# DFT of the rows with the matrix held still and the rows moving, and the coefficients turned 8 rows at a time

## The edit

The DFT matrix is now the stationary operand (128x64) and the rows move, 4 rows x 128 latitudes = 512 columns in one matmul. Two groups share a PSUM bank, one on partitions 0 to 63 and one on 64 to 127. The result has the coefficient on the partitions, so ScalarE copies the bank to SBUF, four 128x128 transposes turn it back (two rows each), and VectorE copies the turned bank into `fourier`. ScalarE's pass over the rows is gone: VectorE multiplies the DFT matrix by the sample's scale once per sample, and the transform of the bias, computed once, is added in ScalarE's copy. The load ring has four groups and waits for `dft_done`; `fourier` has two buffers. TensorE's program is written so that the DFT of the next 8 rows stands ahead of the turn of the present 8.

```diff
--- before.py
+++ after.py
@@ -1031,20 +1031,28 @@
 
             with ExitStack() as scope:
                 sb, ps, sem = alloc(scope)
+                NR = 4
+                SETS = min(2, B)
                 legendre = sb("an_legendre", [L, MODES, P])
                 dft = sb("dft", [P, 2, RI_M])
                 quad = sb("quad", [P, 1])
                 analysis = sb("analysis", [P, MODES, L])
-                rows = [sb(f"an_rows{i}", [P, 2, RG * P]) for i in range(2)]
-                normed = [sb(f"an_normed{i}", [P, 2, RG * P]) for i in range(2)]
-                now = sb("an_now", [P, 2, 2])
-                fourier = sb("fourier", [P, P, RI_M])
+                rows = [sb(f"an_rows{i}", [P, 2, RG * P]) for i in range(NR)]
+                dft_now = [sb(f"dft_now{i}", [P, 2, RI_M]) for i in range(2)]
+                shift = sb("an_shift", [P, B])
+                shift_now = [sb(f"an_shift_now{i}", [P, 1]) for i in range(2)]
+                now = sb("an_now", [P, 2])
+                by_k = [sb(f"by_k{i}", [P, RG * P]) for i in range(2)]
+                fourier = [sb(f"fourier{i}", [P, P, RI_M]) for i in range(2)]
+                kbank = [ps(f"an_kbank{i}", [P, RG * P]) for i in range(2)]
                 fbank = [ps(f"fbank{i}", [P, 512]) for i in range(2)]
                 lbank = [ps(f"lbank{i}", [P, MODES // 2, L]) for i in range(2)]
-                names = "const_loaded now_ready normed_done dft_done fourier_done legendre_done spec_done pct_turned pct_ready".split()
+                names = """const_loaded shift_done shift_ready now_ready scaled dft_done by_k_done turned fourier_done legendre_done
+                    spec_done pct_turned pct_ready""".split()
                 S = {k: sem("an_" + k) for k in names}
-                rows_loaded = [sem(f"an_rows_loaded{i}") for i in range(2)]
+                rows_loaded = [sem(f"an_rows_loaded{i}") for i in range(NR)]
                 block = scope.enter_context(nc.Block(name="analysis"))
+                RING = 2
                 PAIRS = GPS // 2
 
                 @block.sync
@@ -1052,14 +1060,14 @@
                     sp.dma_start(dft[:], c_dft).then_inc(S["const_loaded"], 16)
                     sp.dma_start(quad[:], quad_w.rearrange("(t a) -> t a", a=1)).then_inc(S["const_loaded"], 16)
                     sp.dma_start(legendre[:], pct[0:L, 0:MODES, :]).then_inc(S["const_loaded"], 16)
-                    for i in range(2):
+                    for i in range(NR):
                         sp.dma_start(rows[i][:].rearrange("p h k -> p (h k)"), x1_groups[:, i, :]) \
                             .then_inc(rows_loaded[i], 16)
-                    with sp.Fori(0, NG // 2 - 1) as t:
-                        for i in range(2):
-                            sp.wait_ge(S["normed_done"], t * 4 + 2 * i + 2)
+                    with sp.Fori(0, NG // NR - 1) as t:
+                        for i in range(NR):
+                            sp.wait_ge(S["dft_done"], t * NR + i + 1)
                             sp.dma_start(rows[i][:].rearrange("p h k -> p (h k)"),
-                                         x1_groups[:, bass.ds(t * 2 + 2 + i, 1), :].rearrange("p a k -> p (a k)")).then_inc(rows_loaded[i], 16)
+                                         x1_groups[:, bass.ds(t * NR + NR + i, 1), :].rearrange("p a k -> p (a k)")).then_inc(rows_loaded[i], 16)
 
                 @block.tensor
                 def _(pe):
@@ -1071,32 +1079,57 @@
                         mm = nc.tensor.transpose(fbank[0][:, k * L:(k + 1) * L], legendre[:, m, :], mat("eye")[0:L, 0:L])
                         if k == MODES // 2 - 1:
                             mm.then_inc(S["pct_turned"], 1)
+                    for g in range(2):
+                        for h in range(2):
+                            mm = nc.tensor.matmul(kbank[1][g * RI_M:(g + 1) * RI_M, 0:B], dft[:, h, :], gn_bias[:, :, h],
+                                                  start=(h == 0), stop=(h == 1))
+                    mm.then_inc(S["shift_done"], 1)
                     pe.wait_ge(S["pct_ready"], 2)
 
-                    def fourier_of(i, t):
-                        pe.wait_ge(S["normed_done"], t * 4 + 2 * i + 2)
-                        pe.wait_ge(S["fourier_done"], t * 2)
+                    def dft_of(t, i, s):
+                        u = t * 2 + i
+                        pe.wait_ge(S["by_k_done"], u + RING - 1)
+                        for g in range(2):
+                            pe.wait_ge(rows_loaded[2 * i + g], t * 16 + 16)
+                            for h in range(2):
+                                mm = nc.tensor.matmul(kbank[i][g * RI_M:(g + 1) * RI_M, :], dft_now[s][:, h, :], rows[2 * i + g][:, h, :],
+                                                      start=(h == 0), stop=(h == 1))
+                            mm.then_inc(S["dft_done"], 1)
+
+                    def turn(t, i):
+                        u = t * 2 + i
+                        pe.wait_ge(S["by_k_done"], u + RING + 1)
+                        pe.wait_ge(S["fourier_done"], u + RING - 1)
                         for r in range(RG):
-                            for h in range(2):
-                                mm = nc.tensor.matmul(fbank[i][:, r * RI_M:(r + 1) * RI_M], normed[i][:, h, r * P:(r + 1) * P],
-                                                      dft[:, h, :], start=(h == 0), stop=(h == 1), skip_group_check=True)
-                        mm.then_inc(S["dft_done"], 1)
-
-                    with pe.Fori(0, B) as b:
-                        with pe.Fori(0, PAIRS) as j:
-                            t = b * PAIRS + j
-                            fourier_of(0, t)
-                            fourier_of(1, t)
-
-                        pe.wait_ge(S["fourier_done"], (b + 1) * GPS)
-                        for k in range(4):
-                            ri, mh = k // 2, k % 2
-                            pe.wait_ge(S["spec_done"], b * 4 + (0, 0, 1, 2)[k])
-                            for m in range(MODES // 2):
-                                mode = mh * (MODES // 2) + m
-                                mm = nc.tensor.matmul(lbank[k % 2][:, m, :], fourier[:, :, ri * MODES + mode],
-                                                      analysis[:, mode, :], start=True, stop=True)
-                            mm.then_inc(S["legendre_done"], 1)
+                            mm = nc.tensor.transpose(fbank[i][:, r * P:(r + 1) * P], by_k[i][:, r * P:(r + 1) * P], mat("eye"))
+                        mm.then_inc(S["turned"], 1)
+
+                    with pe.Fori(0, B // SETS) as bb:
+                        for s in range(SETS):
+                            b = bb * SETS + s
+                            first = b * (PAIRS // 2)
+                            pe.wait_ge(S["scaled"], b * 2 + 2)
+                            dft_of(first, 0, s)
+                            with pe.Fori(0, PAIRS // 2 - 1) as j:
+                                t = first + j
+                                dft_of(t, 1, s)
+                                turn(t, 0)
+                                dft_of(t + 1, 0, s)
+                                turn(t, 1)
+                            last = first + (PAIRS // 2 - 1)
+                            dft_of(last, 1, s)
+                            turn(last, 0)
+                            turn(last, 1)
+
+                            pe.wait_ge(S["fourier_done"], (b + 1) * PAIRS + RING)
+                            for k in range(4):
+                                ri, mh = k // 2, k % 2
+                                pe.wait_ge(S["spec_done"], b * 4 + (0, 0, 1, 2)[k])
+                                for m in range(MODES // 2):
+                                    mode = mh * (MODES // 2) + m
+                                    mm = nc.tensor.matmul(lbank[k % 2][:, m, :], fourier[s][:, :, ri * MODES + mode],
+                                                          analysis[:, mode, :], start=True, stop=True)
+                                mm.then_inc(S["legendre_done"], 1)
 
                 @block.scalar
                 def _(act):
@@ -1106,39 +1139,51 @@
                         nc.scalar.activation(analysis[:, m * (MODES // 2):(m + 1) * (MODES // 2), :],
                                              fbank[0][:].rearrange("p (m l) -> p m l", l=L), ACT.Copy, scale=quad[:, 0:1]) \
                             .then_inc(S["pct_ready"], 1)
-                    with act.Fori(0, B) as b:
-                        with act.Fori(0, PAIRS) as j:
-                            t = b * PAIRS + j
-                            act.wait_ge(S["now_ready"], b * 2 + 2)
-                            for i in range(2):
-                                act.wait_ge(rows_loaded[i], t * 16 + 16)
-                                act.wait_ge(S["dft_done"], t * 2)
-                                for h in range(2):
-                                    nc.scalar.activation(normed[i][:, h, :], rows[i][:, h], ACT.Identity,
```

(63 more changed lines are left out.)

## The computation

```python
x = x + _L0_conv_ref(_gn(x), ...)
v = _gn(x)                                        # one mean and variance per sample and group
xf = jnp.fft.rfft(v, axis=-1) * (2.0 * jnp.pi / nlon)
x_spec = jnp.einsum('lmt,bctm->bclm', pct * w, xf)        # only l < 32, m < 32 are used
out_block = jnp.einsum('bilm,iolm->bolm', x_spec[:, :, :32, :32], wc[:, :, :32, :32])
xf_out = jnp.einsum('lmt,bclm->bctm', pct, out_spec)      # out_spec: out_block, else zero
x = x + jnp.fft.irfft(xf_out, n=nlon, axis=-1) * nlon
```

## Where the time went without the edit

| | before |
|---|---|
| median of 3 runs | 19,002.92 us (19,001.92 to 19,003.64) |
| profiled execution's own time | 19,009.84 us |
| its span | 19,008.0 us |
| mean granted TensorE clock | 0.92 |
| PE busy | 17,786.7 us (94%) |
| PEld (weight loads) busy | 15,303.5 us (81%) |
| DVE busy | 15,228.4 us (80%) |
| ACT busy | 7,711.3 us (41%) |
| POOL busy | 6,747.1 us (35%) |
| first and last start of a DFT matmul | 15,376.4 us and 16,708.3 us |

### One profiled run, no edit

One profiled execution on the slowest core, in us unless ns is written; L12 is line 12 of the kernel. 1 busy time (PEld: TensorE's weight loads), 2 busy tenths in 40 slices (PEclk: granted clock), 3 DMA queues, 4 the chain that ended last, 5 costly groups with the idle time before them and its releaser, 6 DMA issues. The chain is left out here.

```text
span 19008.0 us, 370546 instructions
## 1 busy us (share of the span) xinstructions
PE 17786.7 (94%) x124807; PEld 15303.5 (81%) x125834; DVE 15228.4 (80%) x20080; ACT 7711.3 (41%) x14158; POOL 6747.1 (35%) x3601
## 2 busy tenths in 40 slices
PE   6799999999999999999999999999999988877788
PEld 5688888888888888888888888888888878877766
DVE  7899999999999999999999999999999931100033
ACT  0344444444444444444444444444444432200033
POOL 0344444444444444444444444444444410000011
PEclk9899999999999999999999999999999965555589
DMA  8000000000000001000000000000000023344367
GB/s 291 29 31 31 33 33 31 32 34 31 31 32 34 31 31 35 31 31 32 34 31 31 32 34 31 32 34 31 31 32 34 31 82 96 97 117 112 114 249 275
DMA packets 894534, 1149.54 MB, mean 60 GB/s; under 512 B 38000, under 2 KB 762992, under 8 KB 894192
## 3 DMA queue, kind: packets, MB, share of 16 engines
q1 hardware_dynamic: 857648, 1015.01, 16.4%
q0 software_dynamic: 36864, 134.23, 1.7%
HBM read 880.66 MB, written 268.44 MB: 60 GB/s over the span
## 5 line engine op out<-in xcount | busy, mean ns | idle before, releaser
L493 POOL TENSOR_TENSOR prod_old<-prod_old,co_src 128x512 f32<-128x512 f32 x1537 | 2173.0, 1414 | 3598.3 <-DVE minus_dab L582 2303.6
L886 PE MATMUL cbank<-conv_w,convin 128*128 128x128 f32 x24720 | 3093.7, 275 | 53.9
L886 PEld LDWEIGHTS cbank<-conv_w,convin 128*128 128x128 f32 x24720 | 3003.4, 192 | 38.7 <-issue 0.7
L924 PE MATMUL sum_bank<-mats,prod_c 128*128 128x128 f32 x20504 | 2686.6, 274 | 119.2 <-DVE prod_c L579 119.2
L924 PE MATMUL sum_bank<-mats,prod_w 128*128 128x128 f32 x20504 | 2686.3, 274 | 17.2
L579 DVE TENSOR_TENSOR prod_c<-co_cross,h_bank 128x1020 f32<-128x1020 f32 (+1 forms) x4100 | 2625.8, 681 | 0.0
L804 ACT COPY h_turned<-sum_bank 128x512 f32<-128x512 f32 x2051 | 1200.8, 585 | 3351.4 <-PE sum_bank L924 3351.4
L924 PEld LDWEIGHTS sum_bank<-mats,prod_c 128*128 128x128 f32 x20504 | 2296.6, 141 | 240.3 <-DVE prod_c L579 240.1
L579 DVE TENSOR_TENSOR prod_w<-co_cross,h_bank 128x1024 f32<-128x1024 f32 x2050 | 2483.3, 1211 | 0.0
L924 PEld LDWEIGHTS sum_bank<-mats,prod_w 128*128 128x128 f32 x20504 | 2295.4, 141 | 137.9 <-DVE prod_w L579 137.9
L493 POOL TENSOR_TENSOR s<-x,norm_scale 128x1536 f32<-128x1536 f32 x258 | 889.9, 3449 | 2442.1 <-ACT f L737 1883.9
(11 more groups left out here) (153 smaller groups left out, 30794.7 us busy)
## 6 DMA issues: line engine op xcount, KB each, us to landing
x<-in_x SPq DMA_DIRECT2D x515, 512.0 KB, 4.2
stat_rows<-in_x SPq DMA_DIRECT2D x256, 512.0 KB, 4.9
x_scratch<-x_tile SPq DMA_DIRECT2D x256, 512.0 KB, 2.6
an_rows<-x_scratch SPq DMA_DIRECT2D x256, 512.0 KB, 3.8
wl<-in_L_conv_weights SPq DMA_DIRECT2D x16, 8192.0 KB, 55.7
sy_rows<-x_scratch SPq DMA_DIRECT2D x256, 512.0 KB, 6.1
y<-sy_out POOLq DMA_DIRECT2D x256, 512.0 KB, 6.8
x<-in_x SPq DMA_DIRECT2D x518, 128.0 KB, 3.7
```

The source lines that it names most:

```text
L493: nc.gpsimd.tensor_tensor(out, a, b, op).then_inc(done, 1)
L886: mm = nc.tensor.matmul(cbank[:, :, :, g4 * CB:(g4 + 1) * CB], convin[:, g, dx:dx + P], conv_w[:, g, dx], start=False, stop=(g4 == NB_ // ...
L924: mm = nc.tensor.matmul(bank[:, h, r], tile[:, r, h * HALF:(h + 1) * HALF], mat(through), is_transpose=True, start=(start and h == 0 and r ...
```

## Forecast, written ahead of the run

TensorE was taken to bound the analysis stage: DFT and turns 486, Legendre 215 and draining 32 us replace 1359 us, 626 us less, partly given back at low clock. Predicted 18,400 us, range 18,310 to 18,720.

## On the chip

The edit saved 3.5% of the run time.

The changed kernel takes 18,336.27 us (median of 4 runs, 18,334.31 to 18,347.82) beside 19,003.28 us of the kernel before in the same comparison: 667 us less, ratio 0.965, 95% interval 0.9633 to 0.9666. The forecast was 18,400 us with a range of 18,310 to 18,720.

The account below looks back on a forecast made before the run.

Parts of the forecast that it names:

- full clock outside the Legendre products: Analysis stage after the change: TensorE granted full clock for DFT and turns, given 70 to 75%.
- the new operand streams nearly always: Ground for full clock: the new stationary operand fills half the columns but streams nearly always, and turns fill all.
- The normalising pass: Analysis stage: TensorE no longer waits for ScalarE's pass over the rows, 119.0 us in the profiled window of 67 pairs.
- The cost of the new DFT: Analysis stage at full clock: 3.25 + 0.55 = 3.8 us for 8 rows, 128 x 3.8 = 486 us.
- the sum that put the 8 records one after the other: DFT of 8 rows: 8 records of 512 columns at about 406 ns each at full clock, 3.25 us.
- the loads, taken as sufficient: Row loads in the analysis stage: at the first stage's 310 GB/s, 1 MB takes 3.4 us, which allows the 3.8 us.
- four turns: Turning the DFT result of 8 rows: 128-column turns at 138 ns near full clock, 0.55 us.
- 215 us for the Legendre products: Analysis stage: Legendre products stay at about 215 us after the change; 224 us was the figure from the profile before.
- draining around them: Around the Legendre products: perhaps 4 us a sample, 32 us in all.
- time at low clock: After each Legendre part: low clock gives back part of the 626 us; no separate size stated.
- a clock that stays at 0.50: Analysis stage: 8 rows cost 6.5 + 1.1 = 7.6 us, kernel only to about 18,840 us; no separate chance stated.
- the likely case: Analysis stage: 1359 - (486 + 215 + 32) = 626 us less, given back in part by time at low clock.

## Afterwards

### Why the prediction was right, and where terms of it were off

**The main cause is the clock.** Before the change the whole analysis stage ran at a granted clock of 0.50 (1.2 GHz), and each DFT record cost 221 ns; after it the DFT and turns run at 1.00. With the moving columns of the old kernel doubled, and nothing else changed, the clock in the DFT rose from 0.50 to 1.00, a record fell from 221 to 126 ns, and the kernel from 18,998.91 to 18,610.45 us: 388 of the change's 667 us. In that run the 128-column records started 213 ns apart while the clock was still at 0.50, as the 64-column ones had, and 112 ns apart at 1.00, so the gain is the clock's and the added columns were free. In the changed kernel itself the clock was never taken back to 0.50, so its share there was not measured. The forecast of full clock outside the Legendre products, given 70 to 75%, came true. Its ground, that the new operand streams nearly always, is not what separates the cases. What TensorE did in each: 64-column records at 0.50, even when busy 46.12 of 50 us with the normalising pass left out; 128-column records with a 1.69 us gap in every 5.53 us at 1.00; 512-column records on 64 array columns, with the turns, at 1.00. The share of time that TensorE was busy does not sort these cases. The Trainium skill, page "TensorE: Matmul & The Clock Gate", section "What's actually happening", states that the array runs at 1.2 or 2.4 GHz, and that the lower is the default, which activity releases; the traces agree with the two levels (0.50 and 1.00), and show besides that an engine busy for 92% of a window can stay at the lower.

**The normalising pass: right in kind, smaller alone.** The prediction took as gone all waiting of TensorE for ScalarE's pass over the rows, 1.78 us for 8 rows, 228 us in all. Leaving the pass out of the old kernel gave 149 us (18,849.63 us), as a wait of 0.65 us for VectorE's copies came up behind it. Both parts together, doubled columns and no pass, gave 541 us (18,458.57 us), the sum of the two. The remaining 126 us of the 667 go with the swap of the operands and the second `fourier` buffer, which were not taken apart.

**The cost of the new DFT: two errors that cancelled.** The prediction had TensorE as the bound at 3.8 us for 8 rows, and the loads just below, 3.4 us. Measured was 3.7 us, but for another reason, so that this term came out right was luck. The 64 coefficients of one group fill half the array's columns and those of the other group the other half, and their matmuls run side by side: when the changed kernel loaded only its first four groups and used them for all rows, 8 records took 1.94 us and 8 rows 2.46 us, and the records of the two groups started in pairs, 13 ns apart. With both groups then put on the same half, the records started one by one, 8 of them took 3.65 us, and the kernel rose from 18,205.33 to 18,422.35 us. So TensorE alone would need 2.46 us, and the loads set the pace, at the cost of 127 us against rows loaded once. The step that failed is the sum that put the 8 records one after the other (3.25 us, where 1.94 us was measured), and with it the naming of the bound; the loads, taken as sufficient, were the limit, at 291 GB/s or 3.6 us for 8 rows and not the 3.4 us taken from the first stage. Whether a deeper ring than four groups would bring the rows sooner is open: the DMA engines were busy 85 to 88% of the time here, and 96% at the first stage's 310 GB/s. Two sizes in the sum were a little low besides. A record of 512 columns costs about 430 ns when alone and not 406, which was the mean of a group with some records at full clock in it (at 0.50 its 256-column records start 427 ns apart). And four turns add 0.59 us and not 0.55. The Trainium skill, same page, section "Part 3: Packing small matmuls — row/col tiling", states that matmuls whose outputs start at different partition groups fall on different column groups and overlap, and gives 2.38 times for three of 32 columns; the factor here is 3.65 / 1.94 = 1.9 for two of 64.

**Fewer instructions were not it.** The matmuls of the changed kernel cut into four of 128 columns, 32 records for 8 rows as before the change, took 18,374.09 us: still 625 us less than before, and the clock in the DFT still 1.00. The loads hide part of what the cut in number is worth: the 32 small records take TensorE 3.33 us for 8 rows, the 8 large ones 1.94 us when the rows are there.

**Legendre and the ends.** The prediction gave 215 us for the Legendre products and 32 us for draining around them. The products took 223.9 us, as before the change; no reason had been given for the 9 us less. The clock plays no part in it: in the changed kernel about a tenth of the records still run at 1.00 and the rest at 0.50, and they start 217 ns apart at both. The drains were cheap: 7.9 us of waiting for the last copies over 8 samples, and about 4 us at less than full clock at each start.

**The sum.** Predicted for the stage after: 733 us; measured from the first turn of the Legendre table to the last product: 705 us, from 1368 us. The kernel came out 64 us below the forecast of 18,400 us: 733 - 705 = 28 us are the stage after, 1368 - 1359 = 9 us the stage before, 18,400 - (19,003 - 626) = 23 us are what the forecast had set aside for time at low clock, and 667 - 663 = 4 us lie outside the stage. The 18,840 us named for a clock that stays at 0.50 leave out the 32 us of draining and the 9 us less for Legendre that the likely case counts; with these it would be 18,864 us.

### What to carry to other kernels

When a stage of matmuls shows a granted clock of 0.50, read its time as two factors, the records and the clock, and try at once what longer moving streams do, even useless ones: twice the columns for the same stationary loads cost nothing and took 388 us off here. Not every record gains from the clock: the 32-column Legendre records started 217 ns apart at 0.50 and at 1.00. When a stationary operand is 64 columns wide, put two independent products on the two halves of the output partitions: 1.94 against 3.65 us for 8 records. The second product must be ready when the first starts: with its rows late the same 8 records took 3.11 us (median). Then look at the loads again, as busy time of matmuls can hide a wait: the DFT's busy time was 370.2 us with loads and 263.9 us without, for the same records.

### What the runs showed that was not expected

- Busy 46.12 of 50 us with 64-column records left the clock at 0.50; busy 34.50 of 50 us with 128-column ones had it at 1.00.
- Stationary loads of 64 columns lasted 137 to 140 ns each, yet with 128-column matmuls the records and loads of one group started every 109 ns, so the loads overlapped each other within one half of the array.
- The 32-column Legendre records started 217 ns apart, with stationary loads of 310 ns, at a clock of 0.50 and of 1.00 alike. The 64-column DFT records before started 213 ns apart at 0.50, and the doubled ones 213 ns at 0.50 and 112 ns at 1.00. Their stationary operands differ in layout (the Legendre one is read from `fourier` in steps of 64 elements); that this is the reason was not tested.
- The two single changes added almost exactly (388 + 149 against 541 us), though both lie in the same loop: one shortened the records, the other the gap between them.
- The two groups stand one behind the other in TensorE's program, four records each, and yet on two halves of the array they start together: when no rows are reloaded, the first stationary loads of the two groups start 13 ns apart (median) on two halves and 1.34 us apart on one.
